# Two recurrent layers: the input gate's state product split in two parts, its sum read by ScalarE, input products and waits moved

## What was changed

The input gate's product with the state is now made in two halves of 8 matmuls each: one with the state's high part, as soon as that is written, and one with the low part, after the forget gate's and g's products. Both add into the same 16 sums, which ScalarE reads from PSUM; VectorE's sum of i goes away, and so do the low part's own columns. The input products of i take 16 matmuls of 32 columns in place of 8 of 64. The forget gate's product is now first after the whole state. VectorE multiplies f by the cell, ScalarE writes g and i to where the scan reads them. The input products are dealt 16 to a slot, four of them ahead of f's product in three slots of four, and the bias products are spread over two slots. VectorE's waits for GpSimd stand between the state's high part and `h0_all`, one in the same slot as before and one two slots later. The diff, cut to its core:

```diff
...
-        g_new = sb("g_new", [P, S])
-        i_gate = sb("i_gate", [P, S])
+        f_gate = sb("f_gate", [P, S])
-        cell_pairs = [sb(f"cell_pairs{i}", [P, 2 * S + 2]) for i in range(2)]
-        f_pairs = sb("f_pairs", [P, 2 * S])
+        i_pairs = sb("i_pairs", [P, 2 * S])
+        cell_terms_at = sb("cell_terms_at", [P, 2 * S])
+        cell = sb("cell", [P, 2 * S])
         t_cell = sb("t_cell", [P, S])
...
-        b_gh = [bank(f"b_g_hid{i}") for i in range(2)]
-        b_fu = [bank(f"b_f_out{i}") for i in range(2)]
+        b_ih = [bank(f"b_i_hid{i}") for i in range(2)]
+        b_gu = [bank(f"b_g_out{i}") for i in range(2)]
-        b_i = [bank(f"b_i{i}") for i in range(2)]
-        BANKS = [(b_gh, 0, 2), (b_fu, 2, 2), (b_om, 4, 3), (b_i, 7, 1)]
+        b_f = [bank(f"b_f{i}") for i in range(2)]
+        BANKS = [(b_ih, 0, 2), (b_gu, 2, 2), (b_om, 4, 3), (b_f, 7, 1)]
-        s_g, s_hid = section(b_gh, 0), section(b_gh, 1)
-        s_f, s_out = section(b_fu, 0), section(b_fu, 1)
-        s_o, s_i = section(b_om, 0), section(b_i, 0)
+        s_i, s_hid = section(b_ih, 0), section(b_ih, 1)
+        s_g, s_out = section(b_gu, 0), section(b_gu, 1)
+        s_o, s_f = section(b_om, 0), section(b_f, 0)
...
@@ -263,16 +260,17 @@
                 u = t - LAG
                 c, tt = t // CH, t % CH
                 if t < STEPS:
-                    act.wait_ge(z_i_ready, t + 1)
-                    act.activation(i_gate[:, :], z_i[:, :], ACT.Sigmoid, scale=1 / ACC)
+                    act.wait_ge(z_f_ready, t + 1)
+                    act.activation(f_gate[:, :], z_f[:, :], ACT.Sigmoid, scale=1 / ACC).then_inc(f_ready, 1)
+                    act.wait_ge(i_summed, t + 1)
+                    act.activation(halves(odd(i_pairs)), s_i[c % 2][:, tt, :, :, 0], ACT.Sigmoid,
+                                   scale=1 / ACC).then_inc(i_ready, 1)
                     act.wait_ge(z_g_ready, t + 1)
-                    act.activation(g_new[:, :], z_g[:, :], ACT.Tanh, scale=1 / ACC).then_inc(g_ready, 1)
-                    act.wait_ge(z_f_ready, t + 1)
-                    act.activation(odd(f_pairs), z_f[:, :], ACT.Sigmoid, scale=1 / ACC).then_inc(cell_terms, 1)
+                    act.activation(even(cell_terms_at), z_g[:, :], ACT.Tanh, scale=1 / ACC).then_inc(cell_terms, 1)
                     act.wait_ge(z_o_ready, t + 1)
                     act.activation(o_gate[:, :], z_o[:, :], ACT.Sigmoid, scale=1 / ACC)
-                    act.wait_ge(cell_ready, t + 1)
-                    act.activation(t_cell[:, :], cell_of(t + 1), ACT.Tanh).then_inc(cell_tanh, 1)
+                    act.wait_ge(cell_ready, t + 2)
+                    act.activation(t_cell[:, :], odd(cell), ACT.Tanh).then_inc(cell_tanh, 1)
                 if 0 <= u:
                     act.wait_ge(z_hid_ready, u + 1)
                     act.activation(fourth(hid_fours, 2), z_hid[:, :], ACT.Sigmoid, scale=1 / ACC).then_inc(mem_terms, 1)
@@ -305,8 +303,7 @@
             low(0)
             dve.wait_ge(dma_small, 48)
-            for pairs in cell_pairs:
-                V.memset(pairs[:, :], 0.0)
+            V.memset(cell[:, :], 0.0).then_inc(cell_ready, 1)
             c3 = halves(cond[:, :])
             V.tensor_scalar_mul(h_part(h0_parts, 0), c3, VS)
             V.tensor_scalar_mul(h_part(h1_parts, 0), c3, VS)
@@ -345,15 +342,12 @@
                 c, tt = t // CH, t % CH
                 p0, p1 = c % 2, (c - LAG // CH) % 2
                 l0, l1 = t < STEPS, 0 <= u
-                if l0 and tt == 0 and c >= 2:
-                    dve.wait_ge(x1_sum, c - 1)
-                if u > 0 and (u - 1) % CH == 0 and (u - 1) // CH >= 2:
-                    dve.wait_ge(out_ready, (u - 1) // CH - 1)
                 if l0:
-                    dve.wait_ge(i_summed, t + 1)
-                    add_parts(z_i, s_i[p0][:, tt], z_i_ready)
+                    dve.wait_ge(f_summed, t + 1)
+                    add_parts(z_f, s_f[p0][:, tt], z_f_ready)
                 if 0 < u:
+                    if t - 2 >= STEPS and (u - 1) % CH == 0:
+                        dve.wait_ge(out_ready, (u - 1) // CH - 1)
                     second_state(u - 1)
                 if l0:
                     dve.wait_ge(g_summed, t + 1)
@@ -361,19 +355,15 @@
                 if 0 < u:
                     second_high(u - 1)
                 if l0:
-                    dve.wait_ge(f_summed, t + 1)
-                    add_parts(z_f, s_f[p0][:, tt], z_f_ready)
+                    dve.wait_ge(f_ready, t + 1)
+                    V.tensor_tensor(odd(cell_terms_at), f_gate[:, :], odd(cell), ALU.mult).then_inc(cell_terms, 1)
                 if 0 < u:
                     second_low(u - 1)
                 if l0:
-                    dve.wait_ge(g_ready, t + 1)
-                    V.tensor_tensor(cell_pairs[t % 2][:, 1:1 + 2 * S].rearrange("p (s two) -> p s two", two=2)[:, :, 1],
-                                    i_gate[:, :], g_new[:, :], ALU.mult).then_inc(cell_terms, 1)
                     dve.wait_ge(o_summed, t + 1)
                     add_parts(z_o, s_o[p0][:, tt], z_o_ready)
                     dve.wait_ge(cell_terms, 2 * t + 2)
-                    V.tensor_tensor_scan(out=cell_pairs[(t + 1) % 2][:, 0:2 * S], data0=f_pairs[:, :],
-                                         data1=cell_pairs[t % 2][:, 1:1 + 2 * S], initial=0.0,
+                    V.tensor_tensor_scan(out=cell[:, :], data0=i_pairs[:, :], data1=cell_terms_at[:, :], initial=0.0,
                                          op0=ALU.mult, op1=ALU.add).then_inc(cell_ready, 1)
                 if l1:
                     dve.wait_ge(hid_summed, u + 1)
@@ -381,7 +371,12 @@
                 if l0:
                     dve.wait_ge(cell_tanh, t + 1)
                     V.scalar_tensor_tensor(out=h_part(h0_parts, 0), in0=halves(o_gate[:, :]), scalar=VS,
-                                           in1=halves(t_cell[:, :]), op0=ALU.mult, op1=ALU.mult)
+                                           in1=halves(t_cell[:, :]), op0=ALU.mult, op1=ALU.mult).then_inc(h0_high, 1)
+                    if tt == 0 and c >= 2:
+                        dve.wait_ge(x1_sum, c - 1)
+                    if tt == CH - 1 and t + 2 - LAG > 0 and (t + 1 - LAG) // CH >= 2:
+                        dve.wait_ge(out_ready, (t + 1 - LAG) // CH - 1)
                     V.tensor_tensor(h0_all[:, i0, :], o_gate[:, :], t_cell[:, :], ALU.mult).then_inc(h0_whole, 1)
                 if l1:
                     dve.wait_ge(out_summed, u + 1)
@@ -412,24 +407,29 @@
             def tile(n, q, k, m):
                 return wparts[n][:, q, k, m * P:(m + 1) * P]
-            def biases_in(par):
-                for banks, first, count in BANKS:
-                    mm(banks[par][:, 0:count * SECTION].rearrange("p (n q) -> p n q", q=PART)[:, :, 0], bias_rows[:, :],
-                       chosen[:, first * SPAN:(first + count) * SPAN], start=True)
-            def first_layer(par):
-                return [(s[par], j, m) for s, ms in ((s_g, G), (s_i, I), (s_f, F), (s_o, O)) for j, m in enumerate(ms)]
-            def second_layer(par):
-                return [(s[par], j, m) for s, ms in ((s_mem, MEM), (s_hid, HID), (s_out, OUT)) for j, m in enumerate(ms)]
-            PER = PART * K
-            def inputs(rows, matrix, values, lo, hi):
-                for n in range(lo, hi):
-                    sums, j, m = rows[n // PER]
-                    q, k = n % PER // K, n % K
-                    mm(sums[:, :, j], tile(matrix, q, k, m), values[:, k])
+            def biases_in(par, n):
+                banks, first, count = BANKS[n]
+                mm(banks[par][:, 0:count * SECTION].rearrange("p (n q) -> p n q", q=PART)[:, :, 0], bias_rows[:, :],
+                   chosen[:, first * SPAN:(first + count) * SPAN], start=True)
+            PER = PART * K * K
+            FIRST_LAYER = 5 * PER
+            def first_inputs(values, par, lo, hi):
+                for n in range(max(lo, 0), min(hi, 2 * PER)):
+                    j, q, k, part = n // PER, n // (K * PART) % PART, n // PART % K, n % PART
+                    mm(s_i[par][:, :, j, :, 0], tile("wx0", q, k, I[j]), values[:, k, :, :, part])
+                for n in range(max(lo - 2 * PER, 0), min(hi - 2 * PER, 3 * PER)):
+                    sums, tiles = ((s_f, F), (s_g, G), (s_o, O))[n // PER]
+                    j, q, k = n // (PART * K) % K, n // K % PART, n % K
+                    mm(sums[par][:, :, j], tile("wx0", q, k, tiles[j]), values[:, k])
+            def second_inputs(values, par, lo, hi):
+                for n in range(max(lo, 0), min(hi, 3 * PER)):
+                    sums, tiles = ((s_mem, MEM), (s_hid, HID), (s_out, OUT))[n // PER]
+                    j, q, k = n // (PART * K) % K, n // K % PART, n % K
+                    mm(sums[par][:, :, j], tile("wx1", q, k, tiles[j]), values[:, k])
             def x_of(c):
```

(85 more changed lines are left out.)

## The program it belongs to

```python
def step(carry, xw_t):                     # first layer, xW = x @ Wx + b
    prev_h, prev_c = carry
    a = xw_t + prev_h @ Wh
    i = jax.nn.sigmoid(a[:, :Hdim])
    f = jax.nn.sigmoid(a[:, Hdim:2 * Hdim])
    o = jax.nn.sigmoid(a[:, 2 * Hdim:3 * Hdim])
    g = jnp.tanh(a[:, 3 * Hdim:])
    next_c = f * prev_c + i * g
    next_h = o * jnp.tanh(next_c)
    return ((next_h, next_c), next_h)
...
def step(h, x_t):                          # second layer, x = x + first layer
    fused = jax.nn.sigmoid(jnp.concatenate([x_t, h], axis=-1) @ w_W + w_b)
    hidden_state, output_state = jnp.split(fused, 2, axis=-1)
    memory_state = x_t @ wx_W + wx_b + hidden_state * (h @ wh_W + wh_b)
    h_new = output_state * h + (1.0 - output_state) * jnp.tanh(memory_state)
    return (h_new, h_new)
```

## The kernel as it stood

| | us |
|---|---|
| time, median of 3 (lowest, highest) | 1285.36 (1284.99, 1286.09) |
| the profiled execution's own time | 1283.11 |
| span of its trace | 1281.1 |
| busy: TensorE matmul / weight load | 1139.2 / 1032.8 |
| busy: VectorE / ScalarE / GpSimd | 1121.4 / 884.1 / 312.5 |
| chain that ended last: TensorE / VectorE / issue / ScalarE | 63% / 31% / 4% / 1% |

### One profiled run, no edit

One profiled execution on the slowest core, in us unless ns is written; L12 is line 12 of the kernel. 1 busy time (PEld: TensorE's weight loads), 2 busy tenths in 40 slices (PEclk: granted clock), 3 DMA queues, 4 the chain that ended last, 5 costly groups with the idle time before them and its releaser, 6 DMA issues.

```text
span 1281.1 us, 86943 instructions
## 1 busy us (share of the span) xinstructions
PE 1139.2 (89%) x36360; PEld 1032.8 (81%) x36360; DVE 1121.4 (88%) x8208; ACT 884.1 (69%) x4102; POOL 312.5 (24%) x1074
## 2 busy tenths in 40 slices
PE   4899999999999999999999999999999999999995
PEld 3788888888888888888888888888888888888884
DVE  5888888888888888888888888888888888888886
ACT  4677777777777777777777777767777776777774
POOL 3122222222221222221222221222222222212211
PEclk8999999999999999999999999999999999999997
DMA  6000000000000000000000000000000000000000
GB/s 248 4 8 8 9 4 9 8 8 9 8 4 9 8 9 9 4 8 8 9 8 8 5 8 8 9 8 9 4 9 9 8 8 9 4 8 9 8 9 6
DMA packets 6072, 17.64 MB, mean 14 GB/s; under 512 B 784, under 2 KB 4912, under 8 KB 5296
## 3 DMA queue, kind: packets, MB, share of 16 engines
q1 hardware_dynamic: 5680, 12.09, 2.5%
HBM read 7.89 MB, written 4.19 MB: 9 GB/s over the span
## 4 chain that ended last, share of the span: by engine, by line
PE 63%; DVE 31%; issue 4%; ACT 1%; DMA 0%; DVEq 0%; POOLq 0%; POOL 0%; ACTq 0%
PE b_g_hid L410 24%; PE b_i L410 17%; PE b_o_mem L410 12%; PE b_f_out L410 10%; DVE z_hid L301 8%; DVE h_parts L383 6%; DVE h_parts L391 5%; DVE z_out L301 4%; DVE h_all L385 3%; DVE h_parts L339 1%; DVE h_parts L335 1%; DVE z_i L301 1%; DVE h_all L329 0%; DMA stage<-wx 0%; DVE wx_parts L296 0%
## 5 line engine op out<-in xcount | busy, mean ns | idle before, releaser
L410 PE MATMUL b_g_hid<-h_parts,wh_parts 128*128 128x32 f16 x8192 | 367.0, 177 | 18.8 <-DVE h_parts L339 18.5
L410 PE MATMUL b_o_mem<-h_parts,wh_parts 128*128 128x32 f16 x8192 | 360.0, 176 | 0.0
L410 PE MATMUL b_f_out<-h_parts,wh_parts 128*128 128x32 f16 x8192 | 360.0, 176 | 0.0
L410 PEld LDWEIGHTS b_g_hid<-h_parts,wh_parts 128*128 128x128 f16 x8192 | 274.8, 96 | 58.9 <-DVE h_parts L339 41.0
L410 PE MATMUL b_i<-h_parts,wh_parts 128*128 128x32 f16 x4096 | 187.6, 178 | 107.2 <-DVE h_parts L391 90.4
L410 PEld LDWEIGHTS b_o_mem<-h_parts,wh_parts 128*128 128x128 f16 x8192 | 277.4, 96 | 0.0
L410 PEld LDWEIGHTS b_f_out<-h_parts,wh_parts 128*128 128x128 f16 x8192 | 277.4, 96 | 0.0
L410 PEld LDWEIGHTS b_i<-h_parts,wh_parts 128*128 128x128 f16 x4096 | 136.4, 96 | 167.9 <-DVE h_parts L391 167.9
L241 POOL TENSOR_TENSOR xs<-h_all,xs 128x64 f32<-128x64 f32 x128 | 40.8, 319 | 912.3 <-DVE h_all L385 912.3
L267 ACT ACTIVATE i_gate<-z_i 128x16 f32<-128x16 f32 x512 | 110.5, 216 | 143.5 <-DVE z_i L301 143.5
L301 DVE TENSOR_REDUCE z_i<-b_i 128x16 f32<-128x32 f32 x512 | 98.2, 192 | 79.1 <-PE b_i L410 50.0
(11 more groups left out here) (55 smaller groups left out, 2217.7 us busy)
## 6 DMA issues: line engine op xcount, KB each, us to landing
out<-xs SPq DMA_DIRECT2D x32, 128.0 KB, 1.7
xs<-x SPq DMA_DIRECT2D x1, 3840.0 KB, 17.0
stage<-wx SPq DMA_DIRECT2D x1, 1024.0 KB, 4.8
stage<-wh SPq DMA_DIRECT2D x1, 1024.0 KB, 5.6
stage<-wx SPq DMA_DIRECT2D x1, 768.0 KB, 7.0
stage<-wh SPq DMA_DIRECT2D x1, 768.0 KB, 8.4
xs<-x SPq DMA_DIRECT2D x1, 256.0 KB, 5.1
bias<-biases SPq DMA_DIRECT2D x2, 8.0 KB, 4.3
```

What stands on the lines that cost most here:

```text
L410: return nc.tensor.matmul(o, w, rhs, start=start, stop=True, skip_group_check=True)
```

## Forecast, written ahead of the run

Two chains, the cell chain and TensorE's, were taken to end nearly together. Added TensorE work, +0.13 and about +0.17 us a chunk, makes 38 us in 128 chunks; some 13 come back: 1310 us, range 1268 to 1334.

## Measured

The kernel now needs 9.0% more time.

| | before | after |
|---|---|---|
| time, median (us) | 1285.38 | 1400.77 (1399.88 to 1401.93) |
| ratio | | 1.0898, 95% interval 1.0879 to 1.0916 |
| span of the trace (us) | 1281.1 | 1400.0 |

A forecast was written before the change was run, and what follows sets the result against it.

The forecast's parts named there:

- the place named: TensorE's work ahead of the hidden product, first and second slots: +0.13 and about +0.17, some 0.30 us a chunk.
- A bias product costs what it takes in a row, 0.16 and 0.11 us: Second slot, TensorE: gains two bias products at 0.16 and an estimated 0.11, +0.27, of which about +0.17 us shows.
- The first slot loses two bias products and gains 0.27 by that: First slot, TensorE: 0.40 us more input products, less bias products of 0.16 and an estimated 0.11, +0.13 net.
- Sixteen input products at 0.025: First-layer input products of the input gate, ahead of the hidden product: 0.025 us each, 0.40 a chunk.
- 0.1 of slack in the second slot: Second slot: z_hid stands 0.21 us ahead of the state's product, about 0.1 of it slack, so about +0.17 shows.
- Moving the waits for GpSimd may cost on the new place what it saves: Between the two state products: moved waits can give back 0.08 us in two slots of four, but may cost the same.
- The cell chain keeps its length: From first product to scan: still eight matmuls, one sum, three ScalarE functions, scan; the VectorE sum removed was hidden beside ScalarE.
- the third slot stays: Third slot of a chunk: forecast to keep its time, no change.
- The fourth, forecast to stay: Fourth slot of a chunk: forecast to keep its time, no change.
- 13 in all were forecast to be given back: Whole kernel: a lighter VectorE and the moved waits give back some 13 us of the 38 us added.

## Review

### Why the prediction was wrong

**The main cause.** The change was forecast at 1310 us, 25 more than before, and took 1401, 115 more. Most of that comes from the bias products, the small matmuls that add the biases: they have weights of 64 rows, stood in a row of four before, and now stand alone between products of 128 rows. Each change of depth stops TensorE: about 0.1 us on the way in, 0.14 on the way out. The changed kernel has eight such changes in a chunk of four slots, the kernel before had two. Padding the bias products to 128 rows with zeros, with nothing else changed, shortens the median chunk from 10.54 to 9.83 us, 0.71 of the 0.92 lost (91 of 118 us). The time itself fell by 50 us only, to 1350, since gaps of TensorE came up that the changed kernel hardly has (those over 0.3 us sum up to 51 us, 8 in the changed one; more below). In the kernel before, splitting the bias products over two slots alone cost 49 us (1332.36 against 1283.81), and with 128 rows it cost 2.5 (1287.41 against 1284.96).

**The direction was right, and for the place named:** TensorE's work ahead of the second layer's hidden product in the first two slots. The size was too small by a factor of over four (25 us forecast, 115 measured). The steps:

1. *A bias product costs what it takes in a row, 0.16 and 0.11 us.* This is the step that failed: the term of the sum for the bias products was sized too small, with no cost for standing between products of another depth. A number read inside a row of like instructions was carried to a place where the neighbours are of another kind. Alone they took 0.36 (0.10 in, 0.26 on) and 0.30 (0.08 and 0.22): 0.66 in the second slot, where 0.27 was forecast; that slot grew by 0.61, where 0.17 was forecast. The trace of the kernel before held the warning: the weights of the first bias matmul loaded no earlier than its start, and 0.19 us passed from the last one, of only 64 columns, to the hidden product (lines below).
2. *The first slot loses two bias products and gains 0.27 by that.* It lost nothing: the two left there took about 0.55 with the changes between them, as much as all four in a row (0.54). So the sixteen input products of the input gate showed in full, and the slot grew by 0.49, not 0.13.
3. *Sixteen input products at 0.025.* They took 0.029 each, as the input products of 64 columns do, although they have 32. They read and write every second element; whether that is why was not tried. That is 0.46 instead of 0.40, 8 us in all.
4. *0.1 of slack in the second slot.* There was about 0.2: 0.1 ahead of the state's high part, and about 0.1 where the hidden product had itself waited for the second layer's state. It is small beside step 1.
5. *Moving the waits for GpSimd may cost on the new place what it saves.* It cost nothing there: `h0_all` starts 0.08 us after the state's high part in slots with and without the wait, and the first sum starts at 0.39 instead of 0.48. The gain was real: in the first slot it disappeared behind TensorE, in the fourth it shows (next step).
6. *The cell chain keeps its length.* It got shorter, 1.71 us from the first product to the state's high part in a slot without bias products (1.82 before), as one sum of VectorE is gone and ScalarE reads the input gate from PSUM. It was given back: the early half of the input gate's product and four input products stand between the state's high part and f's product, which now starts 0.63 later instead of 0.53. So the third slot stays, as forecast (2.34 after 2.35). The fourth, forecast to stay, got shorter, 2.25 after 2.42: no input products stand ahead of the f product that follows it, and it no longer waits for GpSimd. That is 22 us, where 13 in all were forecast to be given back.

The lines of the kernel before that held the warning of step 1 (first bias product, weights and matmul; the last one; the hidden product):

```profile
649.38 0.09 PEld L410 LDWEIGHTS b_g_hid<-chosen,bias_rows 64*128 64x128 f16 x1
649.38 0.28 PE L410 MATMUL b_g_hid<-chosen,bias_rows 64*128 64x128 f16 x1
...
649.73 0.26 PE L410 MATMUL b_i<-chosen,bias_rows 64*128 64x64 f16 x1
...
649.92 0.36 PE L410 MATMUL b_g_hid<-h_parts,wh_parts 128*128 128x32 f16 x8
```

The Trainium skill says in "TensorEngine Tiling (Array Packing)", section "Key Properties", that changing the tiling mode drains TensorE. The stops fit that (0.1 us in, 0.14 out), if a product with a contraction of 64 among products of 128 is such a change; no run names the mode. In "TensorE: Matmul & The Clock Gate", section "Back-to-back issue gap", it gives about 60 cycles for an isolated matmul of 1 to 64 columns, some 25 ns. That agrees with the state products here (25 ns at 16 and 32 columns). The input products take 29 ns: those of 64 columns as the same section's formula has it (columns / 2.4 + 2.5, an estimate of 29 ns), those of 32 strided columns more than either gives.

**What is argued and not shown:** the other 0.21 us a chunk (27 us) that padding does not remove. By slots it is 0.18 more in the first, 0.21 more in the second and 0.17 less in the fourth. The sixteen input products of the input gate (0.46) ahead of the hidden product, and in the second slot the work between the state's high part and f's product, would explain the first two, but no run took these out alone.

**What stays open:** with padding the changed kernel should have come to about 1310 us by its median slots and took 1350. The rest is for the most part gaps in TensorE's program, up to 1.5 us, that no wait explains: in each of the three changed kernels with cheaper bias products those over 0.3 us sum up to about 50 us. Most of them (92 of 97 in the padded one) end 2 to 3 us after the start of the last 16 KB load on the instruction queue, so the supply of instructions is suspected. The length of the program and its pace alone are not enough: the kernel before with eight matmuls more in each slot's idle time ran in 1285 us without such gaps, with as many matmuls a us and a 16 KB load as often, every 3.9 us. The Trainium skill says in "Runtime: NRT & Kernel Launch", section "Instruction fetch mechanics", that the cost of crossing a 16 KiB block of instructions is mostly hidden. That agrees with the latter run; whether these gaps are an exception was not settled.

### What to carry to other kernels

Price an instruction by its neighbours too: a small matmul whose weights have another depth than those around it cost its columns and two stops here, 0.24 us, so keep such products together, or pad them with zeros to the depth of the rest. When idle time of an engine is filled with work, look at what then stands between a value and the product that needs it: eight matmuls more cost nothing at the end of a slot, where TensorE waited for the state (1285.43 us against 1284.96). And compare median with mean slots: two runs gained 0.5 to 0.7 us a chunk in the median and lost 0.3 to 0.4 of it again in slots that the medians do not show, mostly to gaps.

### What the runs showed of the hardware

- A change between weights of 64 and of 128 rows costs TensorE about 0.24 us in and out: with 64 rows 0.11 to 0.13 us from the matmul before to the bias matmul and 0.21 to the next one (128 columns); with 128 rows 0.03 and 0.07.
- Rows of zeros cost nothing that can be seen: in a row, a bias product of 128 columns takes 0.06 us with 128 rows and 0.08 with 64, and weights of 128 rows load in 0.10 us against 0.09 for 64.
- TensorE can stand still for 1.5 us at full granted clock (1.00 from 707.0 to 709.0 us) with no wait in the profile that explains it; in the changed kernel with the bias products in a row the mean chunk was 0.46 us longer than the median one, mostly by such gaps, a fifth of it in slots with a fallen clock.
